# A mixture-of-experts block's last stage moved inside the experts' block, each batch loaded once its tiles have landed

## The edit

`combine` is gone; its work is put behind the loop of tiles inside the second block, with eight buffers of a batch each, scaled in place. The batches' loads follow the last tile's loads on SyncE. Each load waits until the semaphore `landed`, which GpSimd raises when the store of a tile has landed, has reached a number for the batch, `due_i`. These numbers are made in the first block: one more copy for each batch on VectorE (`seen`) and six more operations in the table of tiles. GpSimd's wait for the store before now stands ahead of its other two waits.

```diff
@@ tile_table
+    did(v.tensor_scalar(due_n[:, :], A["seen"][:, :], float(MT - 1 - (E - 1) * REG), None, ALU.add))
+    did(v.tensor_scalar(due_n[:, :], due_n[:, :], MT.bit_length() - 1, None, ALU.arith_shift_right))
+    did(v.tensor_copy(due_f[:, :], due_n[:, :]))
+    did(v.tensor_scalar(due_f[:, :], due_f[:, :], ends[:, E - 1:E], nt[:, E - 1:E], ALU.add, ALU.subtract))
+    did(v.tensor_scalar(due_f[:, :], due_f[:, :], 1.0, None, ALU.add))
+    did(v.tensor_copy(A["due_i"][:, :], due_f[:, :]))
@@ attend, tail_6
                 v.tensor_copy(Ff[:, :, TOKEN], token2[:, :])
+                dve.wait_ge(*freed(key))
+                v.tensor_copy(A["seen"][:, b:b + 1], base[:, E - 1:E])
@@ experts
+        z = sb("got", [P, B, TT, D])
+        x1s = sb("x1s", [P, B * TT, D])
...
@@ experts, sync
             sp.sem_inc(passed, 1)
+            for b in range(B):
+
+                due = sp.value_load(A["due_i"][0:1, b:b + 1], min_val=1, max_val=NTILES + 1)
+                sp.wait_ge(landed, due)
+                sp.dma_start(z[:, b, :, :].rearrange("p t n -> p (t n)"),
+                             dram["ys"][b * S:(b + 1) * S, :].rearrange("(p t) n -> p (t n)", p=P)
+                             ).then_inc(z_in[b], 16)
@@ experts, gpsimd
             def tile(j, r, s):
+                if not (isinstance(j, int) and j == 0):
+
+                    pool.wait_ge(y_out[(s - 1) % UNROLL], STORE * (r + 1 if s else r))
+                pool.sem_inc(landed, 1)
                 pool.wait_ge(dest_ready, j + 1)
                 pool.wait_ge(y_read, j + 1)
-                if not (isinstance(j, int) and j == 0):
-
-                    pool.wait_ge(y_out[(s - 1) % UNROLL], STORE * (r + 1 if s else r))
                 pool.sem_inc(passed_g, 1)
...
             for s in range(UNROLL):
                 pool.wait_ge(y_out[s], STORE * (r + 1))
-            pool.sem_inc(passed_g, 1)
+            pool.sem_inc(landed, 1)
@@ experts, scalar
             j, r = tiles(act, tile)
             evacuate(j, r, UNROLL - 1)
+            nc.scalar.preload_act_table_set("natural_log_exp_and_others")
+
+            def rstd(b):
+                act.wait_ge(var_ready, b + 1)
+                nc.scalar.activation(lnv[:, b, :], mv[:, b, :, 1], ACT.Ln, bias=A["eps_ln"][:, :]).then_inc(ln_done, 1)
+                act.wait_ge(ln_done, b + 1)
+                nc.scalar.activation(rr[:, b, :], lnv[:, b, :], ACT.Exp, scale=-0.5).then_inc(rstd_ready, 1)
+
+            def norm(b):
+                act.wait_ge(shifted, b + 1)
+                for t in range(TT):
+                    last = nc.scalar.activation(z[:, b, t, :], z[:, b, t, :], ACT.Identity,
+                                                scale=rr[:, b, t:t + 1], bias=shift[:, b, t:t + 1])
+                last.then_inc(normed_a, 1)
+
+            def store(b):
+                act.wait_ge(normed_v, b + 1)
+                act.dma_start(dram["out"][b * S:(b + 1) * S, :].rearrange("(p t) n -> p (t n)", p=P),
+                             z[:, b, :, :].rearrange("p t n -> p (t n)")).then_inc(out_done, 16)
+
+            for b in range(B):
+                rstd(b)
+                if b > 0:
+                    norm(b - 1)
+                if b > 1:
+                    store(b - 2)
+            norm(B - 1)
+            store(B - 2)
+            store(B - 1)
+            act.wait_ge(out_done, 16 * B)
@@ experts, vector
             tiles(dve, tile)
-def combine(nc, A, dram):
...
+            def scale(b):
+                dve.wait_ge(rstd_ready, b + 1)
+                v.scalar_tensor_tensor(shift[:, b, :], mv[:, b, :, 0], -1.0, rr[:, b, :], ALU.mult, ALU.mult
+                                       ).then_inc(shifted, 1)
+
+            def add_x1(b):
+                dve.wait_ge(normed_a, b + 1)
+                v.tensor_tensor(z[:, b, :, :], z[:, b, :, :], x1s[:, b * TT:(b + 1) * TT, :], ALU.add
+                                ).then_inc(normed_v, 1)
+
+            dve.wait_ge(x1_in, 16)
+
             for b in range(B):
+                dve.wait_ge(z_in[b], 16)
                 for t in range(TT):
+                    last = v.bn_stats(st[:, b, t, :], z[:, b, t, :])
+                last.then_inc(chain, 1)
+                dve.wait_ge(chain, b + 1)
                 for t in range(TT):
+                    last = v.bn_aggr(mv[:, b, t, :], st[:, b, t, :])
                 last.then_inc(var_ready, 1)
                 if b > 0:
+                    scale(b - 1)
                 if b > 1:
                     add_x1(b - 2)
+            scale(B - 1)
             add_x1(B - 2)
             add_x1(B - 1)
@@ sandwich
         attend(nc, A, dram)
-
-        A["x1"], A["x1_in"] = sb("x1s", [P, B * TT, D]), ctx.enter_context(nc.semaphore("x1_in"))
         experts(nc, A, dram)
-        combine(nc, A, dram)
```

More of the change, by code:

```diff
@@ L214, in tile_table @@
     round_f = sb("round_f", [P, 1])
+    due_f = sb("due_f", [P, B])
+    due_n = sb("due_n", [P, B], I32)
     steps = Steps(dve, done, 99, 0)
@@ L1113, in experts @@
         ys = sb("ysb", [P, UNROLL, MT // P, D])
+        z = sb("got", [P, B, TT, D])
+        x1s = sb("x1s", [P, B * TT, D])
+        st = sb("cst", [P, B, TT, 6])
+        mv = sb("cmv", [P, B, TT, 2])
+        lnv = sb("clnv", [P, B, TT])
+        rr = sb("crr", [P, B, TT])
+        shift = sb("shift", [P, B, TT])
         HB = [pb(f"HB{n}", [P, 2 * MT]) for n in range(RING)]
@@ L1124, in experts @@
         h_psum, silu_done, gated, h_hi, h_lo = (sem("h_psum"), sem("silu_done"), sem("gated"), sem("h_hi"), sem("h_lo"))
-        dest_v, dest_ready, x1_in = sem("dest_v"), sem("dest_ready"), A["x1_in"]
+        dest_v, dest_ready, x1_in = sem("dest_v"), sem("dest_ready"), sem("x1_in")
         l2_done, y_read = sem("l2_done"), sem("y_read")
         STORE = 16 * MT // P
-        passed_g, passed = sem("epassed_g"), sem("epassed")
+        landed, passed, passed_g = sem("landed"), sem("epassed"), sem("epassed_g")
+        z_in = [sem(f"z_in{b}") for b in range(B)]
+        var_ready, ln_done, rstd_ready, shifted, chain, normed_a, normed_v, out_done = (
+            sem(n) for n in ("cvar_ready", "cln_done", "crstd_ready", "cshifted", "cchain", "normed_a", "normed_v", "out_done"))
         block = ctx.enter_context(nc.Block())
@@ L1191, in _ @@
             load_x(1, 0, 1)
-            sp.dma_start(A["x1"][:, :, :].rearrange("p (b t) n -> p b (t n)", t=TT),
+            sp.dma_start(x1s[:, :, :].rearrange("p (b t) n -> p b (t n)", t=TT),
                          dram["x1"].rearrange("(b p t) n -> p b (t n)", p=P, t=TT)).then_inc(x1_in, 16)
@@ L1502, in shifts @@
+            def scale(b):
                 dve.wait_ge(rstd_ready, b + 1)
-                v.scalar_tensor_tensor(shift[:, n, :], mv[:, n, :, 0], -1.0, rr[:, n, :], ALU.mult, ALU.mult
+                v.scalar_tensor_tensor(shift[:, b, :], mv[:, b, :, 0], -1.0, rr[:, b, :], ALU.mult, ALU.mult
                                        ).then_inc(shifted, 1)
             def add_x1(b):
[L1507 to L1510, removed]
@@ L1512, in _ @@
-            dve.wait_ge(A["x1_in"], 16)
+                dve.wait_ge(normed_a, b + 1)
+                v.tensor_tensor(z[:, b, :, :], z[:, b, :, :], x1s[:, b * TT:(b + 1) * TT, :], ALU.add
+                                ).then_inc(normed_v, 1)
+            dve.wait_ge(x1_in, 16)
             for b in range(B):
-                n, r = b % RB, b // RB
-                dve.wait_ge(z_in[n], 16 * (r + 1))
+                dve.wait_ge(z_in[b], 16)
                 for t in range(TT):
-                    last = v.bn_stats(st[:, n, t, :], z[:, n, t, :])
-                s.did(last)
-                s.settle()
+                    last = v.bn_stats(st[:, b, t, :], z[:, b, t, :])
+                last.then_inc(chain, 1)
+                dve.wait_ge(chain, b + 1)
@@ L1520, in _ @@
                 for t in range(TT):
-                    last = v.bn_aggr(mv[:, n, t, :], st[:, n, t, :])
+                    last = v.bn_aggr(mv[:, b, t, :], st[:, b, t, :])
                 last.then_inc(var_ready, 1)
                 if b > 0:
-                    shifts(b - 1)
+                    scale(b - 1)
                 if b > 1:
                     add_x1(b - 2)
-            shifts(B - 1)
+            scale(B - 1)
             add_x1(B - 2)
@@ L1543, in sandwich @@
              "counts": sb("counts", [P, E]), "own_f": sb("own_f", [P, NT1, MT // P]),
+             "seen": sb("seen", [P, B]), "due_i": sb("due_i", [P, B], I32),
              "row_i": sb("row_i", [P, NT1], I32),
```

## The program it belongs to

```python
x = x + layernorm(attention(layernorm(x), ...))     # two attentions inside; gives x1
xs = layernorm(x).reshape(-1, D)                    # 4096 tokens
topw, sel = top_k(xs @ gate_w, 2)                   # two experts for each token
comb = (one_hot(sel, E) * softmax(topw)[..., None]).sum(axis=1)
out = 0
for i in range(E):
    h = silu(xs @ w1[i]) * (xs @ w3[i])
    out = out + comb[:, i:i+1] * (h @ w2[i])
x = x + layernorm(out)                              # the last stage
```

## The kernel as it stood

| what | before |
|---|---|
| time, median of 3 runs | 1417.77 us (1416.51 to 1418.86) |
| the profiled execution, its own time | 1419.16 us |
| its span in the trace | 1417.4 us |
| busy: TensorE, VectorE, ScalarE, GpSimd | 87%, 62%, 42%, 17% of the span |
| TensorE, last of 40 equal slices | 0 tenths busy |
| stores of tiles (two for each tile) | 72, mean 1582 ns |

### Profiler output for the unedited kernel

The page is one execution under the profiler, slowest core; times in us unless marked ns, Lnnn a source line. Parts: engine busy times, 40 slices in busy tenths (PEclk is TensorE's granted clock), DMA queues, the critical chain, the costliest instruction groups (busy, mean ns, idle before and its releaser), DMA issues. The chain is left out here.

```text
span 1417.4 us, 30555 instructions
## 1 busy us (share of the span) xinstructions
PE 1240.1 (87%) x9706; PEld 954.4 (67%) x9707; DVE 876.0 (62%) x2495; ACT 591.8 (42%) x1185; POOL 238.4 (17%) x213
## 2 busy tenths in 40 slices
PE   3699999898989999878509999999999999999970
PEld 2345555555545455544309999999999999999960
DVE  5445464757666565765436576676767666657646
ACT  2366656465655556443112242323332324224215
POOL 2000000020203021022220111111111111121220
PEclk9799999999999999999659999999999999999995
DMA  3554546556464555553483331414141414241226
GB/s 81 140 130 118 134 120 149 134 137 155 119 145 124 126 137 147 150 139 101 145 286 116 75 77 30 119 30 119 30 119 30 119 30 119 34 109 35 40 24 237
DMA packets 97484, 156.14 MB, mean 110 GB/s; under 512 B 9456, under 2 KB 73712, under 8 KB 93296
## 3 DMA queue, kind: packets, MB, share of 16 engines
q1 hardware_dynamic: 82800, 132.85, 34.8%
q0 software_dynamic: 13440, 17.97, 7.4%
q10 hardware_dynamic: 1152, 4.19, 0.8%
HBM read 95.82 MB, written 59.16 MB: 109 GB/s over the span
## 5 line engine op out<-in xcount | busy, mean ns | idle before, releaser
L1256 PE MATMUL HB<-hx,hi 128*128 128x256 f32 x1152 | 326.1, 283 | 2.5 <-DVE lx L1375 2.5
L1256 PE MATMUL HB<-lx,hi 128*128 128x256 f32 x1152 | 322.4, 280 | 0.0
L1256 PE MATMUL HB<-hx,lo 128*128 128x256 f32 x1152 | 322.3, 280 | 0.0
L741 ACT ACTIVATE probs<-SC 128x768 f32<-128x768 f32 (+1 forms) x320 | 257.3, 830 | 137.2 <-PE SC L600 135.6
L1344 ACT ACTIVATE gate_s<-HB 128x256 f32<-128x256 f32 x288 | 107.7, 381 | 347.0 <-PE HB L1256 341.6
L596 PE MATMUL SC<-QS,KS 128*128 128x384 f32 (+1 forms) x576 | 210.5, 444 | 15.7 <-DMA QS<-q_stack 9.8
L1256 PEld LDWEIGHTS HB<-hx,hi 128*128 128x128 f32 x1152 | 219.0, 190 | 2.9 <-DVE lo L1361 2.9
L1256 PEld LDWEIGHTS HB<-lx,hi 128*128 128x128 f32 x1152 | 217.4, 189 | 0.0
L1256 PEld LDWEIGHTS HB<-hx,lo 128*128 128x128 f32 x1152 | 217.3, 189 | 0.0
L1406 DVE TENSOR_TENSOR prod<-gate_s,HB 128x256 f32<-128x256 f32 x288 | 120.8, 419 | 155.9 <-ACT gate_s L1344 112.0
L1218 POOL DMA_INDIRECT ys<-ysb,dest_u x72 | 113.9, 1582 | 542.0 <-ACT ysb L1328 515.3
(11 more groups left out here) (157 smaller groups left out, 1565.1 us busy)
## 6 DMA issues: line engine op xcount, KB each, us to landing
QS<-q_stack SPq DMA_DIRECT2D x64, 512.0 KB, 10.0
raw_w<-in_w SPq DMA_DIRECT2D x96, 256.0 KB, 3.4
q_stack<-hl_q SPq DMA_DIRECT2D x64, 256.0 KB
xg<-xs SPq DMA_DIRECT2D x38, 260.0 KB, 2.8
k_stack<-hl_k SPq DMA_DIRECT2D x32, 256.0 KB
KS<-k_stack SPq DMA_DIRECT2D x32, 256.0 KB, 7.5
ys<-pads SPq DMA_DIRECT2D x1, 4352.0 KB, 15.5
Xin<-in_x SPq DMA_DIRECT2D x8, 512.0 KB, 12.7
```

The lines of the kernel that those rows point to most:

```text
L741: nc.scalar.activation(spread(probs[:, c % 4, 0:1], [[512, nb], [1, cols]]), spread(SC[c % 2][:, 0:1], [[512, nb], [1, cols]]), ACT.Exp, s ...
L1256: last = mm(out, w[:, a, c], x[:, s, a, :], start=(a == 0 and p == 0), stop=(a == DH - 1 and p == 2))
```

## Expected

After the last tile, a tail with TensorE idle was taken as the bound. VectorE's start at 1371.1 plus 30.35 gave 1401.4 us; with up to 1 us for added operations, 1402 was expected, 8 times in 10 between 1398 and 1407.

## Timing with the edit

The edit saved 0.75% of the run time.

| | before | changed |
|---|---|---|
| time, median (nine runs each) | 1418.99 us | 1408.76 us (1404.45 to 1412.99) |
| ratio to the kernel before, 95% interval | | 0.9925 (0.9909 to 0.9941) |
| the profiled execution, its own time | 1419.16 us | 1412.75 us |
| its span | 1417.4 us | 1411.0 us |
| end of VectorE's last product to the span's end | 47.3 us | 36.9 us |

The kernel is faster by 10.2 us in the medians, against 16 us forecast, and its time lies outside the range of 1398 to 1407. The two profiled spans differ by 6.4 us only, because this execution came to the end of its loop 4.0 us later; from there to the end the two traces differ by 10.4 us. That later start is no cost of the change, as five more traces show further down. A ratio is estimated from the single runs of both kernels, so it is not exactly the quotient of the two medians.

What follows compares the result with a forecast made beforehand.

Steps and rivals of the forecast that it cites:

- the barrier and the reading back of `ys`: Between VectorE's last product and first statistics: both leave the 16.94 us gap, as early batches' loads run during the last tile.
- the last batch: End of the tail: its load after the last scatter is ready at 1387.0, before VectorE comes to it at 1390.7.
- the rest of the stage: From VectorE's first statistics to the span's end: the work of a batch is unchanged, 30.35 us.
- ScalarE's table load: After ScalarE's last eviction: starts at 1372.8, lasts 1.28 us to 1374.1, and shifts little.
- The added table operations: Before a 21.23 us idle stretch of VectorE: priced with the eight small copies at up to 1 us together.
- the time in which VectorE leaves the loop: Between VectorE's last product at 1370.1 and its start on the batches at about 1371.1: an estimated 1 us.

## Looking back

### Why the prediction was too hopeful

**What held.** The forecast said that the barrier and the reading back of `ys` would leave the path between the loop and the last stage. They did: loads start at 1365.7, some 8 us before VectorE's last product ends, and VectorE's idle stretch fell from 16.9 us, ended by a load, to 7.4 us, in which no load is waited for. That is where the gain comes from: 9.6 of the 10.4 us by which the two traces differ behind VectorE's last product. It said that the last batch, which needs the last store, would be there in time: the eighth batch's statistics started 18.9 us after the first without a wait. It took the rest of the stage as unchanged, 30.35 us; it was 29.5, as two short waits for reloaded buffers (0.5 us together) went too. ScalarE's table load ended at 1378.1 and delayed nothing. The added table operations cost nothing that can be measured: they fill an idle stretch of VectorE, which shrank from 21.2 to 18.7 us, ahead of the experts' block.

**The step that failed: the time in which VectorE leaves the loop.** The forecast put it at an estimated 1 us, with no row of the trace behind it; it measured 7.4. This is the main cause of the miss: 16.0 us forecast, less 6.4 for this term, plus 0.8 for the rest of the stage, makes the 10.4 us by which the two traces differ behind the last product, and the medians differ by 10.2. With the loop's spare last round left out, so that VectorE does not branch back, it reached the first statistics 0.45 us after its last product, and the kernel took 1401.2 us, where the forecast had said 1402. The same edit in the kernel before gave 1416.3 us, ratio 0.9991 (0.9971 to 1.001), and left the span behind the last product at 47.1 us (47.3): there nobody waited for VectorE, so its way out cost nothing.

**What the 7.4 us are.** First, the branch back to the loop's head to find an empty round. With quiet DMA engines the next instruction comes 2.8 to 2.9 us after it (the hole), in the kernel before and in the change with the loads of six batches held back until VectorE had left the loop (1401.8 us in all); the only packet that the DMA engines moved in that time is an instruction fetch. In both kernels the nine branches back of the first loop took 0.3 us each, and from 842 to 1310 us, the time in which they fall, the DMA engines moved no instruction packet at all. One of them, in the kernel before:

```profile
L1138 DVEq COMPARE_BRANCH  x1: 56/56/56, 850.7 to 850.7; - x1
L1138 DVEq FUSED_REGOPS  x1: 74/74/74, 851.0 to 851.0; - x1
```

The Trainium skill, in "Runtime: NRT & Kernel Launch", section "Instruction fetch mechanics", says that a taken branch to a target outside the buffered window forces a DMA fetch before execution goes on; the trace agrees, and puts its price at 2.9 us here. Second, 2.0 to 2.1 us of register loads and branches at the loop's head and exit. Third, the change's own loads: with them in flight the hole was 5.6 us in one trace and 4.5 in another, and eight useless loads put into the kernel before, with VectorE's program untouched, stretched its hole from 2.9 to 5.8 us. So the early loads give back 1.6 to 2.8 us of what they win. The traces show that it is the fetch's start that comes later: with quiet DMA engines its packet starts 1.0 us after the branch and the next instruction comes 1.4 to 1.5 us after its end, while in the two traces of the change no instruction packet starts within 2.7 and 3.6 us of the branch. (A packet does not tell for which engine it is.) That the fetch queues behind the packets of the loads is inferred. "DMA: Bandwidth & Descriptors" in the Trainium skill, section "Queues, rings and completion order", has each DMA engine take turns between queues packet by packet, which would let a fetch wait for packets of the loads; no run here shows the order in a queue, nor whether that makes up the whole delay.

**What could have been read beforehand.** In the trace of the kernel before, VectorE's last product ends at 1370.1. Its sequencer's first instruction behind the loop, which loads the number of the last round:

```profile
L1146 DVEq TENSOR_LOAD <-round_i x1: 308/308/308, 1373.9 to 1373.9; - x1
```

It starts 3.8 us after the product. The sequencer's own instructions tell it, while the timeline of the engine shows only one long idle stretch that a load ended. An idle stretch has only its last releaser as a label; taking that one away brings out the one before it.

**What stays open.** Why VectorE alone pays for the branch back: the sequencers of the four other engines took 0.25 to 0.31 us for the same branch. And how much of the time between the changed kernel (1408.8 and 1407.4 us on two occasions) and the variant with held loads (1401.8 us) is more than the 1.7 to 3.0 us by which they differ behind VectorE's last product: the experts' block alone starts up to 7 us apart between executions. That start goes with TensorE's clock: over the stage ahead of it the mean granted clock was 0.93 in the two traces with the latest starts (739.4 us without the change, 742.5 with it) and 0.94 in the five others (735.3 to 736.9).

### What to carry to other kernels

When a change removes the wait that ends an engine's idle stretch, look into that stretch at the engine's sequencer for what else it does in it: leaving a loop, loading registers, fetching code. A round kept as a spare at the end of a loop can cost a branch and a fetch exactly where the critical path passes. Bulk loads moved ahead of a loop's end meet the instruction fetch of the engine that leaves it; here the first two batches were enough to start with, and the others could follow when it was out (1401.8 us).

### What the hardware showed beyond that

From a branch back to a loop's head to the next instruction VectorE took 0.3 us at each of the nine such branches of the first loop, with no instruction fetched around them, and 2.8 to 2.9 us at the end of the second with quiet DMA engines, with one fetch in between; with the DMA engines moving 256 to 361 GB/s in that time it took 4.5 to 5.8 us. Executions of one kernel spread by 7 to 10 us in sets of six or more (1414.1 to 1424.4 us in one set of nine of the kernel before). In the seven traces the experts' block starts up to 7.2 us apart, while its loop took 630.5 to 631.6 us in all of them.
